# A graph convolution's gate: the exponential's result moved from SBUF into PSUM

## What was changed

ScalarE writes the gate's exponential over the first half of z in PSUM instead of back into `lg`, and VectorE's product reads it from there. VectorE makes the softplus term first and the gate's argument second, and ScalarE waits for both. Since z's buffer now holds the gate until the product has read it, the semaphore `z_read`, which was incremented ahead of the product, is gone, and TensorE waits for `msg_ready`, which the product increments, before it writes that buffer again.

```diff
-            def gate_of(g):
+            def gate_of(g, z):
+                act.wait_ge(soft_ready, g + 1)
                 act.wait_ge(gate_arg, g + 1)
-                nc.scalar.activation(lg[:, :, 0:FEAT], lg[:, :, 0:FEAT], ACT.Exp).then_inc(gate_ready, 1)
+                nc.scalar.activation(z[:, :, 0:FEAT], lg[:, :, 0:FEAT], ACT.Exp).then_inc(gate_ready, 1)
...
-                gate_of(g)
+                gate_of(g, ps_z[o % 2])
...
                 pe.wait_ge(group_loaded[s], (i * (CONV_BODY // 2) + (o // 2 + 1)) * (16 * (GROUP + 1)))
-                pe.wait_ge(z_read, g + (CREDIT - 1))
+                pe.wait_ge(msg_ready, g + (CREDIT - 1))
...
                 dve.wait_ge(logs_ready, g + 1)
+                v.scalar_tensor_tensor(out=lg[:, :, FEAT:F2], in0=z[:, :, FEAT:F2], scalar=0.0, in1=lg[:, :, FEAT:F2],
+                                       op0=ALU.max, op1=ALU.add).then_inc(soft_ready, 1)
                 v.scalar_tensor_tensor(out=lg[:, :, 0:FEAT], in0=z[:, :, 0:FEAT], scalar=0.0, in1=lg[:, :, 0:FEAT],
                                        op0=ALU.min, op1=ALU.subtract).then_inc(gate_arg, 1)
-                v.scalar_tensor_tensor(out=lg[:, :, FEAT:F2], in0=z[:, :, FEAT:F2], scalar=0.0, in1=lg[:, :, FEAT:F2],
-                                       op0=ALU.max, op1=ALU.add).then_inc(soft_ready, 1)
...
-            def messages(g, s):
+            def messages(g, s, z):
                 dve.wait_ge(gate_ready, g + 1)
                 dve.wait_ge(soft_ready, g + 1)
-                dve.sem_inc(z_read, 1)
-                v.tensor_tensor(msg[:, s, :, 0:FEAT], lg[:, :, 0:FEAT], lg[:, :, FEAT:F2], ALU.mult).then_inc(msg_ready, 1)
+                v.tensor_tensor(msg[:, s, :, 0:FEAT], z[:, :, 0:FEAT], lg[:, :, FEAT:F2], ALU.mult).then_inc(msg_ready, 1)
...
-                messages(g, o % 2)
+                messages(g, o % 2, ps_z[o % 2])
```

More of the change, by code:

```diff
@@ L263, in build @@
         z_ready = sem("z_ready")
-        z_read = sem("z_read")
         gate_arg = sem("gate_arg")
@@ L850, in _ @@
             dve.sem_inc(batch_kept, CREDIT)
-            dve.sem_inc(z_read, CREDIT)
             dve.sem_inc(msg_ready, CREDIT)
```

## The program it belongs to

```python
# x (12500, 64); 400000 edges (src, dst), sorted by dst; edge_attr (400000, 32)
h = maximum(layernorm(x), 0)
for _ in range(3):                      # three hops
    h = segment_sum(h[src] * edge_weight[:, None], dst)
x = x + h
h = maximum(layernorm(x), 0)            # then one gated convolution
z = concatenate([h[dst], h[src], edge_attr])
msg = sigmoid(z @ Wf + bf) * softplus(z @ Ws + bs)
agg = segment_sum(msg, dst)
x = x + relu((agg + h) @ Wm + bm)
```

## Where the time went without the edit

| what | value |
|---|---|
| time, median of 3 runs | 16410.32 us (16392.08 to 16414.51) |
| profiled execution | 16401.09 us, span 16399.3 us |
| GpSimd (POOL) busy | 12204.5 us, 74% of the span |
| TensorE (PE) busy | 9607.3 us, 59% |
| VectorE (DVE) busy | 7362.6 us, 45% |
| ScalarE (ACT) busy | 5515.8 us, 34% |
| chain that ended last | GpSimd's gathers 67%, issue 25% |
| TensorE's granted clock in the stretch 12200 to 16200 us | 0.85 |

### One profiled run, no edit

The page is one execution under the profiler, slowest core; times in us unless marked ns, Lnnn a source line. Parts: engine busy times, 40 slices in busy tenths (PEclk is TensorE's granted clock), DMA queues, the critical chain, the costliest instruction groups (busy, mean ns, idle before and its releaser), DMA issues.

```text
span 16399.3 us, 246263 instructions
## 1 busy us (share of the span) xinstructions
PE 9607.3 (59%) x42773; PEld 5533.6 (34%) x42773; DVE 7362.6 (45%) x18685; ACT 5515.8 (34%) x16598; POOL 12204.5 (74%) x12870
## 2 busy tenths in 40 slices
PE   4555555555555555555555555555566776767777
PEld 2222222223222222222322222222245666656666
DVE  4333333333333333333333333333346777777776
ACT  2333333333333333333333333333324444444443
POOL 6777777776777777777677777777767777777776
PEclk5555555555555555555555555555558888888888
DMA  2111111111111111111111111111126666666665
GB/s 58 26 26 26 26 26 26 26 26 29 26 26 26 26 26 26 26 26 26 29 26 26 26 26 26 26 26 26 26 71 172 167 168 167 169 166 168 167 168 129
DMA packets 1072889, 1028.00 MB, mean 63 GB/s; under 512 B 352686, under 2 KB 848334, under 8 KB 1071948
## 3 DMA queue, kind: packets, MB, share of 16 engines
q0 software_dynamic: 403424, 516.30, 15.4%
q1 hardware_dynamic: 668720, 504.52, 11.0%
q10 hardware_dynamic: 416, 4.43, 0.1%
HBM read 987.28 MB, written 36.87 MB: 62 GB/s over the span
## 4 chain that ended last, share of the span: by engine, by line
POOL 67%; issue 25%; DVE 2%; POOLq 2%; PE 2%; DMA 1%; DVEq 1%; SPq 0%; ACT 0%; ACTq 0%
POOL gathered L430 67%; DMA gathered<-src_table,idx 1%; PE psum L720 1%; DVE acc L947 1%; DVE psum L1041 1%; POOLq L436 0%; POOLq L451 0%; POOLq L435 0%; POOL first_dst L430 0%; DVEq L934 0%; POOLq L437 0%; DVE scratch L1050 0%; DVE scratch L1063 0%; SPq L312 0%; PE psum L712 0%
## 5 line engine op out<-in xcount | busy, mean ns | idle before, releaser
L430 POOL DMA_INDIRECT gathered<-h_table,idx x9375 | 8966.6, 956 | 2956.4 <-issue 2889.5
L705 PE MATMUL psum<-pick,msg 128*65 128x128 f32 x18750 | 6402.2, 444 | 5444.4 <-ACT msg L562 5245.6
L947 DVE TENSOR_TENSOR acc<-acc,psum 65x128 f32 (+1 forms) x12500 | 3532.9, 283 | 6663.2 <-PE psum L705 5334.2
L562 ACT ACTIVATE msg<-gathered,w 128x64 f32<-128x64 f32 x9375 | 3264.9, 348 | 8093.6 <-DMA gathered<-h_table,idx 8093.5
L705 PEld LDWEIGHTS psum<-pick,msg 128*65 128x65 f32 x18750 | 2757.8, 208 | 9088.4 <-issue 7238.1
L430 POOL DMA_INDIRECT gathered<-src_table,idx x3125 | 3038.6, 972 | 954.4 <-issue 932.5
L929 DVE TENSOR_TENSOR pick<-psum,rel 128x640 f32<-128x640 f32 x2500 | 2055.1, 822 | 1262.1 <-issue 1261.3
L784 PE MATMUL psum<-w,scratch 128*128 128x128 bf16 x9375 | 1217.6, 247 | 1176.3 <-DVEq L1056 1153.0
L786 PE MATMUL psum<-w_edge,attr 128*128 128x128 f32 x6250 | 1659.2, 354 | 0.0
L784 PEld LDWEIGHTS psum<-w,scratch 128*128 128x128 bf16 x9375 | 872.6, 113 | 1391.9 <-DVEq L1056 1289.6
L786 PEld LDWEIGHTS psum<-w_edge,attr 128*128 128x128 f32 x6250 | 1178.0, 235 | 0.0
(11 more groups left out here) (125 smaller groups left out, 2182.7 us busy)
## 6 DMA issues: line engine op xcount, KB each, us to landing
w<-dst_by_rank SPq DMA_DIRECT2D x3125, 96.0 KB
gathered<-h_table,idx POOLq DMA_INDIRECT x9375
first_dst<-rel_rows SPq DMA_DIRECT2D x625, 160.0 KB
gathered<-src_table,idx POOLq DMA_INDIRECT x3125
attr<-attr_t SPq DMA_DIRECT2D x625, 80.0 KB
dst_by_rank<-first_dst SPq DMA_DIRECT2D x15, 672.0 KB, 3.2
h_table<-h SPq DMA_DIRECT2D x42, 224.0 KB
h_table<-h SPq DMA_DIRECT2D x4, 1568.0 KB
```

The source lines that it names most:

```text
L430: pool.indirect_dma_start(out=out_ap, out_offset=None, in_=table, in_offset=bass.IndirectOffsetOnAxis(ap=index, axis=0)).then_inc(done, 16)
L562: nc.scalar.activation(msg[:, q % SLOTS, j, 0:FEAT], gathered[:, k, 0:FEAT], ACT.Copy, scale=w[:, bass.ds(t + j, 1)]).then_inc(slot_free, 1)
L705: pe.matmul(ps_sums[q % SLOTS][0:FEAT + 1, j, :], msg[:, q % SLOTS, j, :], pick[:, q, j, :], start=True, stop=True).then_inc(sums_ready, 1)
L947: v.tensor_tensor(to, to, ps_sum[j][0:height], ALU.add).then_inc(sums_added, 1)
```

## Expected

The prediction took GpSimd's gathers to bound the convolution and saw no term in their chain, so the terms summed to 0 us, give or take a few us: 16408 us, range 16372 to 16442.

## Timing with the edit

Change in run time: -0.28%.

The changed kernel took 16358.03 us (median of 6 runs, 16338.1 to 16376.26), the kernel before 16410.38 us (6 runs): ratio 0.9972, 95% interval 0.9959 to 0.9985. That is 46 us faster (0.28% of 16410; the two medians lie 52 us apart), outside the forecast range. Single executions of one kernel can lie some 28 us apart, whatever the kernel: behind the last gather of the convolution 108 to 109 us passed in three of the seven traces and 136 to 137 us in the other four. The time from the start of the convolution's first gather to the end of its last leaves that stretch out: 3990.8 us before, 3945.9 us changed, 44.9 us less.

What follows compares the result with a forecast made beforehand.

Steps and rivals of the forecast that it cites:

- The pace: Convolution: GpSimd sets the pace, a gather taking 972 ns with 305 ns before the next; five gathers cost 6.39 us.
- The exponential's later start: Convolution, ScalarE: the exponential waits for the second in-place sum; about 0.4 us of slack left, so VectorE does not wait.
- TensorE's later permission to overwrite z: Convolution: permission comes after the product, 0.49 us later plus a signal; 0.68 us of room against about 0.54.
- the strongest way to lose: Later release delays the sum over gathered rows by 0.54 us in all 625 groups; 220 us remain, giving 16630 us.
- the third of the prediction: VectorE's product reads one operand from PSUM; similar sums take 0.48 us, the product 0.49, so nothing changes there.
- the other wrong sentence: Convolution: none of the changes is in GpSimd's chain of 5 x 1.277 us a group, so the sum is 0 us.
- a few us for gathers that meet VectorE at another phase: Convolution, GpSimd's gathers: the only allowance beside the sum of 0 us, for meeting VectorE at different moments.

Runs made afterwards that it cites:

- the two pairs of traces: Kernel before and changed kernel, each profiled, then both unchanged profiled once more on one chip; second pair's single executions: 16414.24 us before, 16377.55 us changed.
- the second trace of the kernel before: The kernel before, unchanged, profiled once more on the same chip as the changed kernel; one execution, 16414.24 us.

## Looking back

### Why the prediction was wrong

**The main cause.** The change is 46 us faster because VectorE's product of gate and softplus no longer holds back GpSimd's gathers. Before, both inputs of the product lay in SBUF, and a gather that began while it ran took 1.103 us in the mean where others took 0.956; 310 gathers did so in the 3800 us looked at, 310 x (1.103 - 0.956) = 46 us. With the gate read from PSUM such a gather takes 0.952 us, as any other. GpSimd's gathers set the pace of the convolution: between the end of one and the start of the next no more than 0.32 us passed in any trace, so what they lose or save is the kernel's time (from the first to the last 3990.8 us before, 3945.9 after).

Three runs show it. With the product's operand alone moved to PSUM in the kernel before (and with it TensorE's wait for the product), the whole saving came, ratio 0.9973 (0.9964 to 0.9982). With the operand alone moved back to SBUF in the changed kernel, 29 us of held gathers came back and the ratio rose to 0.9991 (0.9982 to 1.0). With another VectorE operation, the comparison of 0.82 us that makes the picks, given a second SBUF input in the changed kernel, the ratio was 1.0025 (1.0014 to 1.0036), with 78 us of held gathers inside that comparison.

The Trainium skill has the rule, in "SBUF — State Buffer", section "Who interferes with whom": a VectorE instruction with two SBUF inputs contends with a GpSimd instruction that reads SBUF, while one with at most one SBUF input, outside the two-port modes, does not. The traces agree, for gathers, which read their row numbers from `idx` in SBUF: 1.103 us beside the product with two SBUF inputs, 0.952 beside the same product with one. The same section of the Trainium skill says that a `tensor_scalar` can take the shared ports by its two-port mode. VectorE's bf16 comparison of the destination rows, the only such operation in this loop, held gathers to 1.000 us (62 of them) before and 1.001 us (192) after; that this mode is the reason no run here shows.

**The pace.** That GpSimd's gathers bound the convolution was right, and is why the change counted at all.

**The exponential's later start** (it now waits for both in-place sums) was said to leave about 0.4 us of slack; the prediction's own times, 14003.45 and 14003.97, make it 0.5. Right in kind: in the group looked at the exponential ended at 14005.33 and the product began at 14005.92, and no product waited for ScalarE in the changed kernel's groups (137.0 of its 137.4 us idle ended with VectorE's own sum over the gathered rows).

**TensorE's later permission to overwrite z**, after the product instead of before it, was said to fit into the room of 0.68 us between its last matmul and the sum that needs it. Nearly right: VectorE's waits for TensorE before that sum rose from 9.4 to 24.2 us, its waits for gathers fell from 114.1 to 102.5, and GpSimd never stood still for it. So the strongest way to lose, in which this delay falls on every group at a price of 220 us, did not come.

**The step that failed** is the third of the prediction, on the product's operand in PSUM: "so nothing changes there". It compared the product's own duration with one operand in PSUM or SBUF (0.48 and 0.49 us) and stopped. That comparison held, 495 ns before and 492 after. But where an operand lies was priced by what it does to the instruction that reads it, and not by what it does to the engine next to it. From there followed the other wrong sentence, that nothing touches GpSimd's chain of five gathers a group at 1.277 us each. The 1.277 us was taken as a constant of the gather; it held 14 to 15 ns a gather of waiting for VectorE (45.3 and 44.3 us over 3125 gathers in the two pairs of traces). The page of the kernel before had the sign: the same instruction took 956 ns in the hops and 972 ns in the convolution, and 16 ns x 3125 = 50 us is the size of the saving. The term "a few us for gathers that meet VectorE at another phase" should have been these 50 us, at stake in the move of the operand.

**What stays open.** With the product back in SBUF a part of the saving remained: 0.09% by the ratio (15 us, its interval reaches 0), 21 to 24 us by the gathers from first to last. The product held them for 29 us there and for 46 to 49 us in the kernel before, since only 46 of them, in place of 143, met it with 0.3 to 0.4 us left. So the other changes shift VectorE against the gathers. Which of them does it, the new order, the dropped signal or TensorE's later wait, was not run apart.

### What to carry to other kernels

When an engine that sets the end has one instruction over and over, compare that instruction's mean between stages: here a difference of 16 ns in 956, which its idle time does not show, was a wait inside the instruction. Then list, for the longer ones, what the neighbouring engine was running when they began. Beside gathers issued by GpSimd, a VectorE operation with two SBUF inputs can be cheaper with one of them in PSUM, even where it takes the same time itself; the gain is bounded by the stretch seen in the gathers.

### What the runs showed of the hardware

The hold has a sharp form. In the kernel before a gather that began with 0.4 to 0.5 us of the product left took 1.25 us (16 gathers), with 0.3 to 0.4 us left 1.171 (143), with 0.2 to 0.3 left 1.093 (66), with 0.1 to 0.2 left 0.992 (23), with less 0.957: it waits until about 0.13 us before the record of VectorE's operation ends. A gather that began in the first 0.04 us of the product was not held (22 of them, 0.952 to 0.958 us); there the product was the longer one, 0.54 us in the mean instead of 0.49. A product that began during a gather, from 0.1 to 0.9 us after its start, neither stretched that gather nor got longer itself (0.95 to 0.96 us; product 0.49 us).

The bf16 comparison, 0.38 us elsewhere, is held inside a gather as well: in the second trace of the kernel before it took 0.53 us in the mean where it began 0.5 to 0.6 us into a gather (24 of them) and 0.45 us where it began 0.6 to 0.7 us into one (24).
